# Six units begun during the load instead of three, four of them put aside, and GpSimd making the high parts of six load items

**Profiler page.** The page is one execution under the profiler, slowest core; times in us unless marked ns, Lnnn a source line. Parts: engine busy times, 40 slices in busy tenths (PEclk is TensorE's granted clock), DMA queues, the critical chain, the costliest instruction groups (busy, mean ns, idle before and its releaser), DMA issues.

```text
span 401.4 us, 4181 instructions; the slowest of 8 cores (397.5 to 401.4 us)
## 1 busy us (share of the span) xinstructions
PE 359.0 (89%) x1536; PEld 293.0 (73%) x1536; DVE 258.0 (64%) x458; ACT 208.0 (52%) x301; POOL 43.7 (11%) x41
## 2 busy tenths in 40 slices
PE   0064976999999999999999899999999999999996
PEld 0043754887788888888888678888888888888884
DVE  0568779999998776665558895554444544554432
ACT  0775876974345545554345474555554444455331
POOL 0000000790000000003185300000000000000000
PEclk9999789899999999999999999999999999999999
DMA  7999992000000000000000013212222222222223
GB/s 227 300 330 330 310 310 59 18 2 1 0 2 0 0 2 0 0 2 0 0 2 1 0 37 144 75 72 93 106 104 104 107 105 106 104 104 104 106 89 120
DMA packets 18451, 35.91 MB, mean 89 GB/s; under 512 B 1024, under 2 KB 1024, under 8 KB 18432
## 3 DMA queue, kind: packets, MB, share of 16 engines
q1 hardware_dynamic: 18432, 35.66, 26.2%
HBM read 18.88 MB, written 16.78 MB: 89 GB/s over the span
## 4 chain that ended last, share of the span: by engine, by line
PE 68%; SPq 11%; DVE 11%; DMA 4%; POOL 3%; issue 2%; ACT 1%; POOLq 0%; ACTq 0%
PE acc L270 23%; PE acc L271 23%; PE acc L272 23%; SPq L197 10%; DMA ring<-x 4%; DVE x_parts L473 3%; DVE sum_stats L407 2%; POOL ring L240 2%; SPq L204 1%; DVE input_stats L399 1%; DVE w_lo L466 1%; DVE ring L480 1%; DVE th L487 1%; DVE per_channel L433 1%; POOL rstd L235 1%
## 5 line engine op out<-in xcount | busy, mean ns | idle before, releaser
L270 PE MATMUL acc<-x_parts,w_lo 128*128 128x512 f32 x512 | 203.5, 397 | 38.5 <-DVE w_lo L466 34.1
L271 PE MATMUL acc<-x_parts,w_hi 128*128 128x512 f32 x512 | 202.3, 395 | 0.0
L272 PE MATMUL acc<-x_parts,w_hi 128*128 128x512 f32 x512 | 202.2, 395 | 0.0
L305 ACT ACTIVATE x_parts<-ring,moments 128x512 fp32r<-128x512 f32 x128 | 90.5, 721 | 145.4 <-PE acc L272 127.5
L473 DVE SCALAR_TENSOR_TENSOR x_parts<-ring,moments,x_parts 128x512 fp32r<-128x512 f32 x128 | 101.9, 812 | 94.2 <-ACT x_parts L305 94.2
L270 PEld LDWEIGHTS acc<-x_parts,w_lo 128*128 128x128 f32 x512 | 98.0, 191 | 63.0 <-DVE x_parts L473 38.1
L272 PEld LDWEIGHTS acc<-x_parts,w_hi 128*128 128x128 f32 x512 | 97.9, 191 | 20.9
L271 PEld LDWEIGHTS acc<-x_parts,w_hi 128*128 128x128 f32 x512 | 98.0, 191 | 20.3
L480 DVE TENSOR_TENSOR ring<-ring,acc 128x512 f32<-128x512 f32 x100 | 65.1, 683 | 15.6 <-ACT acc L325 15.6
L325 ACT ACTIVATE acc<-acc,bias 128x512 f32<-128x512 f32 x100 | 65.5, 657 | 16.6 <-PE acc L272 15.8
L407 DVE BATCH_NORM_STATS2 sum_stats<-ring 128x6 f32<-128x512 f32 x64 | 40.2, 678 | 4.0 <-POOL ring L240 4.0
(11 more groups left out here) (25 smaller groups left out, 31.8 us busy)
## 6 DMA issues: line engine op xcount, KB each, us to landing
out<-ring SPq DMA_DIRECT2D x15, 1024.0 KB, 4.3
ring<-x SPq DMA_DIRECT2D x4, 1536.0 KB, 17.3
ring<-x SPq DMA_DIRECT2D x8, 512.0 KB, 14.7
ring<-x SPq DMA_DIRECT2D x12, 256.0 KB, 13.0
ring<-x SPq DMA_DIRECT2D x4, 768.0 KB, 18.0
w_raw<-w SPq DMA_DIRECT2D x8, 256.0 KB, 11.4
out<-ring SPq DMA_DIRECT2D x4, 256.0 KB, 2.1
bias<-b SPq DMA_DIRECT2D x1, 4.0 KB, 11.2
```

What stands on the lines that cost most here:

```text
L270: pe.matmul(bank, w_lo[l][:, k, cols], x_hi[:, s], start=first, stop=False)
L271: pe.matmul(bank, w_hi[l][:, k, cols], x_lo[:, s], start=False, stop=False)
L272: pe.matmul(bank, w_hi[l][:, k, cols], x_hi[:, s], start=False, stop=last).then_inc(steps_done, 1)
L305: act.activation(x_hi[:, slots[u, k]], ring[:, k, chunk_of(u)], ACT.Identity, bias=moments[:, l, k, 0, 0:1]).then_inc(hi_ready, 1)
```

**Timings so far.**

| What | Before |
|---|---|
| time, median of 3 runs (lowest to highest) | 405.17 us (404.78 to 405.49) |
| profiled execution, time | 403.18 us |
| profiled execution, span of the slowest core | 401.4 us |
| TensorE matmuls, busy | 359.0 us (89%) |
| VectorE, busy | 258.0 us (64%) |
| ScalarE, busy | 208.0 us (52%) |
| GpSimd, busy | 43.7 us (11%) |

**Task.**

```python
def gn(v, G=32, eps=1e-5):                  # v: (8, 64, 128, 512) fp32
    g = v.reshape(B, H, W, G, C // G)
    m, s = mean(g, axis=(1, 2, 4)), var(g, axis=(1, 2, 4))
    return ((g - m) / sqrt(s + eps)).reshape(v.shape)

x = x + tanh(gn(x) @ W0 + b0)
x = x + tanh(gn(x) @ W1 + b1)
```

**Modification.** Units 0 to 5 are begun during the load. Units 0 and 1 get channel tile 0 there, units 2 and 3 get tiles 0 and 1, and their partial sums are put aside in SBUF; units 4 and 5 get tiles 0, 1 and 2 and are finished first when tile 3 is there, without being put aside. Then units 3, 2, 1, 0 are resumed in this order and merged. GpSimd makes the high parts of six of the load's items; it adds units 3, 2, 1 and 0 to the input once all four are multiplied, and units 4 and 5 are added by VectorE. The statistics of the six early units for the next layer are made later, three outputs for each following unit. Ring slots 0 to 3 serve the first 12 items, and all 8 slots the items from the thirteenth on.

```diff
-EARLY = KT - 1
-EARLY_ORDER = [(0, 1, 2), (1, 2, 0), (2, 0, 1), (1, 0, 2)]
-POOL_UNITS = (*range(EARLY), *range(CHUNKS - 4, CHUNKS))
+EARLY = 6
+KEPT_AFTER = {0: 0, 1: 0, 2: 1, 3: 1}
+RESUMED = (3, 2, 1, 0)
+EARLY_ITEMS = [(0, 0), (1, 0), (2, 0), (3, 0), (2, 1), (3, 1), (4, 0), (4, 1), (5, 0), (5, 1), (4, 2), (5, 2),
+               (4, 3), (5, 3), *((u, k) for u in RESUMED for k in range(KEPT_AFTER[u] + 1, KT))]
+HALVES = {(0, False): 0, (1, False): 1, (2, False): 0, (3, False): 1, (4, False): 0, (5, False): 1,
+          (3, True): 0, (2, True): 1, (1, True): 0, (0, True): 1}
+SHORT_RING = 12
+POOL_HIGHS = [(2, 0), (3, 0), (4, 0), (4, 1), (5, 0), (5, 1)]
+POOL_UNITS = (*RESUMED, *range(CHUNKS - 4, CHUNKS))
 PIECES = [1, 6, 3, 2, 2, 1, 1]
...
     output_count = {output: n + 1 for n, output in enumerate(outputs)}
-    slots = {(u, k): n % KT if u < EARLY else (KT * u + k) % SLOTS for n, (u, k) in enumerate(items)}
...
-        with nc.sbuf_tensor("early_sums", [P, EARLY - 1, KT, CHUNK], F32) as early_sums:
...
-        parts = [early_sums[:, 0], early_sums[:, 1], th]
+        more_sums = sb("more_sums", [P, KT, CHUNK])
+        parts = [early_sums[:, 0], early_sums[:, 1], th, more_sums]
...
+        def resumed(u, k):
+            return u in KEPT_AFTER and k > KEPT_AFTER[u]
+        def segment(u, k):
+            return u, resumed(u, k)
+        def half_of(u, k):
+            return HALVES[u, resumed(u, k)] if u < EARLY else u % 2
         def bank_of(u, k, o):
-            if u < EARLY:
-                return acc[(u == 1) != (k > u and u < EARLY - 1)][o][:, :]
-            return acc[u % 2][o][:, :]
+            return acc[half_of(u, k)][o][:, :]
+        def opens(u, k):
+            return k == 0 or (u in KEPT_AFTER and k == KEPT_AFTER[u] + 1)
+        def closes(u, k):
+            return k == KT - 1 or (u in KEPT_AFTER and k == KEPT_AFTER[u])
+        def merge_count(u, o):
+            return KT * RESUMED.index(u) + o + 1
+        act_highs = [item for item in items if item not in POOL_HIGHS]
+        def high_made(u, k):
+            if (u, k) in POOL_HIGHS:
+                return pool_hi_ready, POOL_HIGHS.index((u, k)) + 1
+            return hi_ready, act_highs.index((u, k)) + 1
         def bank_read(u, k, o):
-            if u < EARLY:
-                kept = {(2, 0): 0, (0, 1): 1, (1, 2): 2}
-                if (u, k) in kept:
-                    return part_kept, KT * kept[u, k] + o + 1
-                return (merged, output_count[1, o]) if (u, k) == (2, 3) else None
-            if u < EARLY + 2:
-                return merged, output_count[{EARLY: 0, EARLY + 1: 2}[u], o]
-            return (tanh_done, output_count[u - 2, o]) if u - 2 in POOL_UNITS else sum_made(u - 2, o)
+            mine = items.index((u, k))
+            before = [i for i in items[:mine] if half_of(*i) == half_of(u, k) and segment(*i) != segment(u, k)]
+            if not before:
+                return None
+            v, again = segment(*before[-1])
+            if v in KEPT_AFTER and not again:
+                return part_kept, KT * v + o + 1
+            if again:
+                return merged, merge_count(v, o)
+            return (tanh_done, output_count[v, o]) if v in POOL_UNITS else sum_made(v, o)
         def th_of(u, o):
-            if u < EARLY:
+            if u in KEPT_AFTER:
                 return parts[u][:, o]
             if u in POOL_UNITS:
                 return th[:, pool_outputs.index((u, o)) % TH_SLOTS]
...
                 pool.wait_ge(tanh_done, output_count[u, o])
                 pool.tensor_tensor(ring[:, o, c], ring[:, o, c], th_of(u, o), ALU.add).then_inc(pool_added, 1)
-            for k in range(KT):
-                invert(0, k)
-            for u in (*EARLY_ORDER[-1], *POOL_UNITS[EARLY:-2]):
+            def high(u, k):
+                pool.wait_ge(mean_ready, k + 1)
+                if slot_before[u, k]:
+                    pool.wait_ge(steps_done, last_use[slot_before[u, k]])
+                pool.tensor_scalar(x_hi[:, slots[u, k]], ring[:, k, u], moments[:, 0, k, 0, 0:1], None, ALU.add)\
+                    .then_inc(pool_hi_ready, 1)
+            invert(0, 0)
+            high(2, 0)
+            high(3, 0)
+            high(4, 0)
+            invert(0, 1)
+            high(4, 1)
+            high(5, 0)
+            high(5, 1)
+            invert(0, 2)
+            invert(0, 3)
+            pool.wait_ge(steps_done, step_count[RESUMED[-1], KT - 1, KT - 1])
+            for u in POOL_UNITS[:-2]:
                 for o in range(KT):
                     add(u, o)
...
-                last = k == KT - 1 or (u < EARLY and k == u)
                 if o == 0:
                     pe.wait_ge(lo_ready, item_count[u, k])
                 if o < len(W_GOES):
                     pe.wait_ge(w_lo_ready, len(W_GOES) * tile(l, k) + o + 1)
-                if first and bank_read(u, k, o):
+                if opens(u, k) and bank_read(u, k, o):
                     pe.wait_ge(*bank_read(u, k, o))
                 s = slots[u, k]
-                pe.matmul(bank, w_lo[l][:, k, cols], x_hi[:, s], start=first, stop=False)
+                pe.matmul(bank, w_lo[l][:, k, cols], x_hi[:, s], start=opens(u, k), stop=False)
                 pe.matmul(bank, w_hi[l][:, k, cols], x_lo[:, s], start=False, stop=False)
-                pe.matmul(bank, w_hi[l][:, k, cols], x_hi[:, s], start=False, stop=last).then_inc(steps_done, 1)
+                pe.matmul(bank, w_hi[l][:, k, cols], x_hi[:, s], start=False, stop=closes(u, k)).then_inc(steps_done, 1)
...
-            sum_input(0)
-            for k in range(KT):
-                first, *others = EARLY_ORDER[k]
-                high(first, k)
-                split_w(0, k)
-                for u in others:
+            def highs(*items):
+                for u, k in items:
                     high(u, k)
-                if k < EARLY:
-                    sum_input(k + 1)
-                    keep_part(k)
+            sum_input(0, 0)
+            sum_input(0, 1)
+            high(0, 0)
+            split_w(0, 0)
+            high(1, 0)
+            sum_input(1, 0)
+            keep_part(0)
+            keep_part(1)
+            sum_input(1, 1)
+            high(2, 1)
+            split_w(0, 1)
+            high(3, 1)
+            sum_input(2, 0)
+            keep_part(2)
+            sum_input(2, 1)
+            keep_part(3)
+            high(4, 2)
+            split_w(0, 2)
+            high(5, 2)
+            sum_input(3, 0)
+            sum_input(3, 1)
+            high(4, 3)
+            split_w(0, 3)
+            highs((5, 3), (3, 2), (3, 3), (2, 2), (2, 3), (1, 1), (1, 2))
             act.wait_ge(bias_come, 16)
-            high_all(EARLY)
-            squash_all(EARLY_ORDER[-1][0])
-            squash_all(EARLY_ORDER[-1][1])
-            high_all(EARLY + 1)
-            squash_all(EARLY_ORDER[-1][2])
-            for k in range(KT - 1):
-                high(EARLY + 2, k)
+            squash_all(4)
+            highs((1, 3), (0, 1))
+            squash_all(5)
+            highs((0, 2), (0, 3))
+            squash_all(3)
+            highs((6, 0), (6, 1))
+            squash_all(2)
+            highs((6, 2), (6, 3), (7, 0))
+            squash_all(1)
+            highs((7, 1), (7, 2))
+            squash_all(0)
+            highs((7, 3), (8, 0), (8, 1), (8, 2))
             for u in range(EARLY + 1, CHUNKS - 3):
...
                 s = slots[u, k]
-                dve.wait_ge(hi_ready, item_count[u, k])
+                dve.wait_ge(*high_made(u, k))
...
                     sum_stats(u, o)
+            owed = iter([(u, o) for u in (4, 5, *RESUMED) for o in range(KT)])
+            def owed_stats(n):
+                for _ in range(n):
+                    sum_stats(*next(owed))
             def during(u):
...
                 for k in range(KT - 1):
                     low(u + 2, k)
...
             dve.wait_ge(zeros_ready, 2)
-            for k in range(KT):
-                for n in range(len(COUNTED)):
-                    if n == len(COUNTED) - 2:
-                        summed_part(k, [(input_stats, k, n)])
-                    else:
-                        input_stats(k, n)
-                    if k and n == 0:
-                        first, *others = EARLY_ORDER[k - 1]
-                        low(first, k - 1)
-                        low_w(0, k - 1)
-                        for u in others:
-                            low(u, k - 1)
+            def lows(*items):
+                for u, k in items:
+                    low(u, k)
+            def count_input(k, n):
+                if n == len(COUNTED) - 2:
+                    summed_part(k, [(input_stats, k, n)])
+                else:
+                    input_stats(k, n)
+            def whole_input(k, first=0):
+                for n in range(first, len(COUNTED)):
+                    count_input(k, n)
                 normalization(0, k, len(COUNTED) * (k + 1), [])
```

(86 more changed lines are left out.)

**Predicted.** The load, through the fourth channel tile's statistics and not TensorE, was taken to bound the kernel where the change acts. 8.1 - 1 - 2 = 5.1 us, plus about 1 for copies, made 6 us: 399.0 us, range 396.0 to 403.5.

**Outcome.** Run time went down by 2.5%.

| What | Before | After |
|---|---|---|
| time, median | 404.98 us | 394.66 us |
| ratio, 95% interval | | 0.9748, 0.9718 to 0.9779 |
| profiled execution, time | 403.18 us | 394.72 us |
| profiled execution, span of the slowest core | 401.4 us | 392.9 us |
| TensorE matmuls, busy | 359.0 us | 355.2 us |

The kernel became 2.5% faster, 10.3 us by the medians and 8.5 us between the two profiled executions.

What follows compares the result with a forecast made beforehand.

Steps and rivals of the forecast that it cites:

- three items fewer behind the gate: In the load: 12 items ready without the fourth tile instead of 9, three more in idle time, 8.1 us off the end.
- The halved clock I expect to stay: TensorE at 68 to 72 us: 11 matmuls in 3.91 us after the idle stretch, expected to stay; no term in the sum.
- 2 us lost: Unit 3's resumption in unit 4's banks: adds behind nine lows (6.8 us), TensorE with 5.4 us of work; 2 us given back.
- About 1 us of the waits for copies: TensorE's 1.7 us of waits for copies: about 1 us gained, units being put aside well ahead of their banks' next use.
- The 34.1 us of waits for low weights: TensorE in 20 to 80 us: 34.1 us of waits for a tile's low weights, taken as idle time inside the load.
- 1 us of delay to the fourth tile: In the load: three more lows on VectorE, with GpSimd's six highs beside them, delay the fourth tile; 1 us given back.

**Why the prediction was wrong.**

The prediction was 399.0 us (396.0 to 403.5) against a measured 394.66: the direction was right, and the gain, forecast at 6 us, was 10.3. In what follows the gate is the first matmul that uses channel tile 3, the last tile to come, and the stretch is the time from the gate to the core's last instruction. Two terms made the forecast gain too small: the clock behind the gate, put at nothing, was worth about 1.0 us in the mean over the cores, and the 2 us charged for unit 3's resumption were 0.3. A third, 1 us for copies, had no place in the sum. A part of the gain, 1.8 us, lies between executions and stays open.

**The main cause, three items fewer behind the gate: right in mechanism and size.** The forecast priced three items at 8.1 us from the steady rate. With the clock at 1.00 behind the gate, the stretch fell from 330.9 to 322.75 us, 8.2 us. When these three items alone were put back behind the gate, and 36 matmuls by zeros kept TensorE as busy ahead of it, the stretch was 330.4 us on each of the six cores at the full clock: 7.7 us of the gain went. What counted was useful work, not a busy TensorE. Nor was it GpSimd's help: with all highs back on ScalarE the stretch was still 322.7 us on two of four such cores, and the mean gate came 0.4 us later. The other two idled 3.8 us ahead of the gate, lost their clock behind it and took about 2 us longer.

**"The halved clock I expect to stay": wrong.** Before, TensorE's clock fell to half for some microseconds after its wait for tile 3, and the forecast let it fall just the same after the change, so that it had no part in the sum. The six cores of eight that lost the clock before have stretches 0.9 to 2.8 us longer; there TensorE idled 2.7 to 3.4 us ahead of the gate and then ran at a mean granted clock of 0.50 to 0.74 for 6 us (the level of 1.2 GHz for part of it, a matmul each 0.43 us where it takes 0.23 at 2.4 GHz). I expected the first 12 items to end near 63 us and 5 us of idle time to follow. On the profiled core after the change tile 1's items began only at 43.41 us, tile 2's followed with no gap, and TensorE idled 2.24 us ahead of the gate at 70.16; seven of eight cores kept 1.00. Only the core with 3.00 us of idle time fell, and lost 1.1 us. Filling the idle time of the kernel before with ten useless matmuls brought its stretch to 330.8 to 330.9 us on five of the six cores that still waited. The term is worth about 1.0 us in the mean over the cores. On the slowest cores the difference is 2.4 us, of which 0.60 us is the wait at 100.52 us for VectorE's addition that the slowest core before also had. The page "TensorE: Matmul & The Clock Gate" of the Trainium skill, in its section "HAM oscillation — how this bites in real kernels", advises for a thin matmul, with short runs between waits for DMA, to restructure the loop so that TensorE stays warm, that is at its full clock. The wait here is one for weights from VectorE, and the trace agrees, with the 0.72 before and 1.00 after of the 6 us behind the gate on the slowest cores.

**"2 us lost" where unit 3 resumes: mis-sized.** Unit 3 goes on in the banks of unit 4, so TensorE waits there for VectorE's additions, which stand behind a queue of lows. That wait was 0.25 to 0.29 us on the seven cores whose clock held. I counted nine lows of 0.75 us from 67 us on. There are eight, and the first one and the low weights come ahead of TensorE's own start; the seven lows between them and unit 4's addition took 4.73 us, 0.68 each, while TensorE had 5.7 us of work. So VectorE's queue and TensorE end almost together.

**"About 1 us of the waits for copies": a term that didn't belong in the sum.** The forecast took back 1 us of the 1.7 us that TensorE waited before for copies of partial sums. Those waits did go, but they lie ahead of the gate, where time is not set by TensorE. Behind the gate there was nothing of them to give back. The 34.1 us of waits for low weights that the forecast places in 20 to 80 us were misread too: the row holds the wait ahead of the very first matmul, and only the other 10.2 us lie between the tiles.

```profile
23.98 0.77 PE L270 MATMUL acc<-x_parts,w_lo 128*128 128x512 f32 x1 [23.98 <-DVE w_lo L466]
```

**"1 us of delay to the fourth tile": right in size in the mean, partly wrong in its cause.** The forecast charged it to three more lows on VectorE and to GpSimd's highs beside them. The gate came 1.2 us later in the mean and 2.1 between the two slowest cores. The three items brought most of it: with them behind the gate it was 0.9 us earlier, in the one execution compared. But GpSimd hardly slowed VectorE: the lows of the load took 0.69 to 0.75 us in VectorE's timeline on the profiled core, but for one of 1.14. The way shows in the timelines of that core after, VectorE's, GpSimd's and ScalarE's in turn:

```profile
37.53 0.21 DVE L497 TENSOR_SCALAR input_stats<-sums,centre 128x1 f32<-128x1 f32 x1 [2.92 <-ACT x_parts L345]
...
50.60 0.75 DVE L553 SCALAR_TENSOR_TENSOR x_parts<-ring,moments,x_parts 128x512 fp32r<-128x512 f32 x1 [2.43 <-POOL x_parts L290]
...
60.14 4.25 DVE L479 BATCH_NORM_STATS2 input_stats<-ring 128x6 f32<-128x512 f32 x7
64.79 0.21 DVE L497 TENSOR_SCALAR input_stats<-sums,centre 128x1 f32<-128x1 f32 x1 [0.40 <-ACT x_parts L345]
```

```profile
49.00 1.56 POOL L290 TENSOR_SCALAR x_parts<-ring,moments 128x512 fp32r<-128x512 f32 x1 [5.65 <-PE acc L330]
```

```profile
34.55 2.86 ACT L345 ACTIVATE x_parts<-ring,centre 128x3072 fp32r<-128x3072 f32 x1
...
58.83 2.85 ACT L345 ACTIVATE x_parts<-ring,centre 128x3072 fp32r<-128x3072 f32 x1
...
61.80 2.87 ACT L345 ACTIVATE x_parts<-ring,centre 128x3072 fp32r<-128x3072 f32 x1
```

The lateness begins with tile 1: ScalarE's second sum of it (34.55 us) stands behind the copies that put units 0 and 1 aside, and VectorE waits 2.92 us for it. Then a high waits for TensorE to free its slot, VectorE waits 2.43 us for that high in the midst of tile 2's statistics, and tile 2 becomes ready late; ScalarE's sums of tile 3 stand behind tile 2's highs and weights and end near 64.7 us. In the kernel before, VectorE's statistics of tile 3 waited for the DMA, and ScalarE's two sums began earlier:

```profile
58.19 1.88 DVE L399 BATCH_NORM_STATS2 input_stats<-ring 128x6 f32<-128x512 f32 x3 [2.33 <-DMA ring<-x]
60.25 2.57 DVE L399 BATCH_NORM_STATS2 input_stats<-ring 128x6 f32<-128x512 f32 x4 [0.18 <-DMA ring<-x]
```

```profile
55.32 2.85 ACT L287 ACTIVATE x_parts<-ring,centre 128x3072 fp32r<-128x3072 f32 x1 [0.29 <-issue]
...
58.30 2.86 ACT L287 ACTIVATE x_parts<-ring,centre 128x3072 fp32r<-128x3072 f32 x1
```

So the last arrivals of the load stopped being the limit, and the work queued on VectorE and ScalarE became it. Between these two cores the rstd of tiles 0 to 3 came 1.1, 3.3, 4.5 and 2.1 us later; the 1.1 us of tile 0 lie ahead of any added work, in the arrival of its input. This chain is read from the traces; no run took only these waits away.

**The sum.** In the mean over the cores: 8.2 from the items (the 0.3 at unit 3 is in it), 1.0 from the clock, 1.2 given back at the gate: 8.0 us, as the mean span fell from 399.3 to 391.3 us. On the slowest cores 8.2 + 2.4 - 2.1 = 8.5 us, which is the step between the two profiled executions. From the forecast's start of 405.17 us that would be 396.7 us. The remaining 1.8 us of the 10.3 lie in timed executions of the kernel before that were slower than its profiled one (403.62 to 405.49 against 403.18), and their cause stays open. What the runs do show is a wide spread: among cores with a mean granted clock of at least 0.98 those of the kernel before took, in later executions, 395.5 to 402.4 us (72 cores, 398.8 in the mean), those of the changed kernel 389.6 to 392.9 (28 cores, 391.5), and the metric takes the slowest.

**What to carry to other kernels.**

Where one late input gates an engine, split the time at the gate: the gate's own moment on every core, and the stretch from gate to end. Useful work moved ahead of the gate comes off the second at the steady rate, if it doesn't hold up those engines that make the gate; waits ahead of the gate belong in no sum, unless they hold up what makes the gate. And look at how long the engine will idle just ahead of the gate, since a filled gap can give the clock back as well.

**What the runs showed of the hardware.**

Beside GpSimd's adds a low of VectorE is twice as long, but beside GpSimd's highs it need not be. The lows of 100 to 125 us in the kernel after, where GpSimd adds from 103.69 us on:

```profile
L553 DVE SCALAR_TENSOR_TENSOR x_parts<-ring,moments,x_parts 128x512 fp32r<-128x512 f32 x9 | 13.4, 1506 | 4.2 <-ACT x_parts L363 4.0
```

Two of the nine began ahead of its adds and took 0.8 us each; the other seven took 1.6 to 1.9. In the load, beside GpSimd's first two highs, VectorE's timeline and then GpSimd's:

```profile
25.75 1.40 DVE L553 SCALAR_TENSOR_TENSOR x_parts<-ring,moments,x_parts 128x512 fp32r<-128x512 f32 x2
```

```profile
23.91 4.59 POOL L290 TENSOR_SCALAR x_parts<-ring,moments 128x512 fp32r<-128x512 f32 x2
```

Two lows took 0.70 us each and GpSimd's highs 2.3 us each, where the later ones took 1.57: here it was GpSimd's that took longer. One low, begun with a high at 41.8 us, took 1.14 us. The Trainium skill, "SBUF — State Buffer", section "Who interferes with whom", says that a VectorE instruction with two SBUF inputs contends with a GpSimd instruction that reads SBUF, and that issue order decides who blocks. That the two contend, the seven long lows and the 2.3 us agree with, one on either side. The order of issue is not borne out by the first highs: they began at 23.91 us, a low of VectorE at 23.96, and that low took 0.72 us.

Useless matmuls in an idle gap ahead of a gate held the granted clock at 1.00 behind it on all six cores that still waited there, where six of eight had lost it without them. On the other two cores the same ten matmuls outlasted the gap and held the gate up.
